# Opening a fused attention and expert kernel batch by batch: first pair's queries in two parts, loads of later folds held, fold 1 ahead of the first scores

## The chip, the cores and the metric

The kernel runs on one core of a Trainium2 chip. The metric is the device time of one execution in microseconds (us). Five engines work side by side, each on its own queue: TensorE (PE, its weight loads shown as PEld), VectorE (DVE), ScalarE (ACT), GpSimd (POOL) and SyncE (SP), which issues all loads and stores. They wait for each other by counting semaphores.

## What is computed

Two batches of 256 tokens of width 256 attend to a context of 512 rows of width 64, with 16 heads, and then pass through a layer of 64 experts of which each token uses 8, and a shared one. Cut to what matters:

```python
# x: (2, 256, 256), ctx: (2, 512, 64)
h = layernorm(x)
q_hk = (h @ Wq.T).reshape(b, s, 16, 128)
q_big = einsum('bshk,hkq->bshq', q_hk, w_kc_q)        # q = 192
kv_rope = ctx * cos + rotate_half(ctx) * sin          # each angle stands twice: repeat(cos(freqs), 2)
q_r = einsum('bshq,hqr->bhsr', q_big, W_qr)
k_r = einsum('bld,hdr->bhlr', kv_rope, W_kr)
attn = softmax(einsum('bhsr,bhlr->bhsl', q_r, k_r))
ctx_c = einsum('bhsl,bld->bhsd', attn, kv_rope)
x = x + tanh(g_xattn) * (einsum('bhsd,hkd->bshk', ctx_c, w_kc_kv).reshape(b, s, 2048) @ Wo.T)
h = layernorm(x)
x = x + tanh(g_ffn) * (sum over the 8 chosen experts of w_e * down_e(silu(gate_e(h)) * up_e(h)) + shared expert)
```

## The kernel before

**Folding.** The weights of each head are multiplied together first, so that the scores need only one product of the tokens with a folded matrix A. The heads go in eight pairs, t = 0 to 7, and the fold of pair f has steps that pass between engines: `fold_r` (TensorE, from the load r) and `copy_rT`; `fold_f` (from the load a) and `copy_F`; `fold_a`; and the split of the result into a rounded part and the rest, `fold_hi` on ACT and `fold_lo` on DVE. The copies are on DVE. Every matrix of the scores is split in this way into hi and lo, so that three matmuls in the fast format give the product almost at full precision. A ring of three slots holds the loads r, a and b.

**Head.** SP issues, in this order, r and a of fold 0, the two batches of x, `con` (identity, cosines, sines, and two stacked identities for the experts, 352 KB), ctx (both batches at once, 256 KB), r and a of folds 1 and 2, three small loads, and b of folds 0 to 2. DVE and ACT take the mean and deviation of x (`variances`, L338) and DVE norms the rows (`normed_rows`). TensorE transposes the four tiles of 128 tokens (`transpose_normed`), ACT and DVE split them (`split_nT_hi`, `split_nT_lo`). GpSimd applies the rotation to the context, three multiplies and two adds per batch (L307 to L314), TensorE transposes the keys (`transpose_keys`), and they are split (`K_split_hi`, `K_split_lo`). `queries(0)` multiplies A of pair 0 with all 512 tokens, six matmuls of 512 columns, and the result is split into Q (`q_hi` on ACT, `q_lo` on DVE, one instruction per head of the pair). `spin` are matmuls of zeros that fill waits of TensorE.

**Attention loop.** It runs over 32 units k = 4t + u, where u gives the batch (u // 2) and the head of the pair (u % 2). For each unit: `scores(k)` on TensorE (four matmuls of 512 columns), `row_max` on DVE, `exponentials` on ACT, `normalise` on DVE, `transposes` on TensorE two units later, `copy_probT` on ACT, and per batch `attend`. The folds and queries of the coming pairs stand in this loop at fixed places, written out by hand per engine. In the loop before, fold_f(1) stands behind the scores of unit 0, fold_a(1) behind those of unit 1, queries(1) and fold_r(2) behind the transposes of unit 2's turn, fold_f(2) behind the scores of unit 3 and fold_a(2) at the end of that turn. From unit 4 on the pattern repeats. Then follow the output projection, the routing, and 33 pairs of experts, for which ACT rounds and GpSimd splits the weights (L297).

Every instruction waits in its engine's queue, so the order written out per engine is the order of the work.

Of the kernel before, what the change touches and what calls it, by code (L numbers as in the profile page):

```python
# [15 lines left out]
P = 128  # L16
# [26 lines left out]
CI, CC, CS, CZ = 0, P, P + NL * DC, P + 2 * NL * DC  # L43
CONSTS = CZ + E
# [3 lines left out]
def gated_cross_attention_moe(nc, x, ctx, consts, gains, w_fold_r, w_fold_a, w_fold_b, gate_w, shared_gate1,  # L48
                              w_experts, routed, out):
    with ExitStack() as stack:  # L50
# [3 lines left out]
        def sem(name):  # L54
# [8 lines left out]
        con = sb("con", [P, CONSTS])  # L63
        gain_raw = sb("gain_raw", [P, 2])
# [72 lines left out]
        cos = con[:, CC:CC + NL * DC].rearrange("p (l d) -> p l d", l=NL)  # L137
        sin = con[:, CS:CS + NL * DC].rearrange("p (l d) -> p l d", l=NL)
        stacked = con[:, CZ:CZ + E]
# [9 lines left out]
        names = """zeros_made ctx_loaded con_loaded small_loaded out_stored  # L149
# [3 lines left out]
            q_made q_hi q_lo scored max_made exp_made inv_made normalised transposed probT_copied  # L153
# [9 lines left out]
        x_loaded = [sem(f"x_loaded{b}") for b in range(B)]  # L163
        w_rows_loaded = [sem(f"w_rows_loaded{i}") for i in range(RING)]
# [50 lines left out]
        def _(sp):  # L215
# [77 lines left out]
        def _(pool):  # L293
# [23 lines left out]
            pool.wait_ge(s["small_loaded"], 48)  # L317
# [12 lines left out]
        def _(act):  # L330
# [4 lines left out]
            for b in range(B):  # L335
# [5 lines left out]
            act.preload_act_table(ACT.Exp)  # L341
# [19 lines left out]
            def q_hi(t, h):  # L361
                act.wait_ge(s["q_made"], t + 1)
                copy(Q[t % 2][h][0:DC, :], bank[Q_BANK][DC * h:DC * h + DC, :], "q_hi")
# [29 lines left out]

            fold_hi(0)
            for tt in range(NT):
                split_nT_hi(tt, tt, "xT1", "xhi1")
            K_split_hi(0)
            q_hi(0, 0)
            q_hi(0, 1)
            K_split_hi(1)  # L400

            for k in range(ALL):
# [17 lines left out]
                if k == 3:  # L420
# [4 lines left out]
                if u and k >= 2:  # L425
                    copy_probT(k - 2)
                exponentials(k)
                if k == UNITS + 2:
                    act.wait_ge(s["small_loaded"], 48)
# [81 lines left out]
        def _(dve):  # L511
# [35 lines left out]
            def q_lo(t, h):  # L547
                hold("q_hi", 2 * t + h + 1)
# [64 lines left out]
            for k in range(ALL):  # L613
# [610 lines left out]
```

## Time and profile before

| | us |
|---|---|
| median of 3 runs (lowest, highest) | 298.91 (298.78, 298.94) |
| the profiled execution | 301.44 |
| its span, from first to last instruction | 299.7 |
| PE busy | 286.8 (96%) |
| PE weight loads busy | 235.2 (78%) |
| DVE busy | 227.6 (76%) |
| ACT busy | 151.9 (51%) |
| POOL busy | 67.6 (23%) |

The span is that of one profiled execution, which takes a little longer than the runs that are only timed. The mean granted clock of TensorE was 0.994 of full speed, 2.4 GHz. By the chain of work that ended last, PE carries 82% of the span, DVE 7%, ACT 4% and DMA 2%.

### The profile page before, as it was taken

Reading aid. Unit: us, or ns where it says so; the run is one execution under the profiler, and the core shown is the slowest. Engines: PE = TensorE matmul, PEld = TensorE weight load, DVE = VectorE, ACT = ScalarE, POOL = GpSimd, SP = SyncE. Lnnn points to the kernel's source line nnn. Section 1 sums busy time; section 2 is a strip of 40 time slices with the busy share of each in tenths; the row PEclk is TensorE's granted clock in tenths of the full one; section 3 lists DMA queues with packets and bytes.
Section 4 is the critical chain, followed back from the end, with each engine's and each line's share of the span. In section 5 each row is a group of like instructions: output and inputs, shape, how many; then the busy total and the mean of one; then the engine's idle time right before and its main releaser. Section 6 shows DMA issues by size and latency. Waiting matters only on the chain.

```text
span 299.7 us, 5303 instructions
## 1 busy us (share of the span) xinstructions
PE 286.8 (96%) x1864; PEld 235.2 (78%) x1864; DVE 227.6 (76%) x414; ACT 151.9 (51%) x305; POOL 67.6 (23%) x48
## 2 busy tenths in 40 slices
PE   7589999999999999899999899999999999999995
PEld 3456677777777777588888788888888888888895
DVE  2577787878787878655588988877877788877876
ACT  2447687878787878885437232333223332233310
POOL 0610000000000000222020334443444334443420
PEclk9889999999999999999999999999999999999999
DMA  7940121303131150031010545544555445545102
GB/s 241 302 100 3 38 92 25 104 15 112 26 103 21 39 198 2 0 107 53 2 52 5 152 148 172 167 130 153 164 174 145 148 155 166 174 128 163 45 1 70
DMA packets 14434, 30.69 MB, mean 102 GB/s; under 512 B 2192, under 2 KB 2960, under 8 KB 14416
## 3 DMA queue, kind: packets, MB, share of 16 engines
q1 hardware_dynamic: 14416, 30.45, 32.7%
q8 instruction: 11, 0.18, 0.2%
q14 instruction: 7, 0.06, 0.1%
HBM read 29.79 MB, written 0.66 MB: 102 GB/s over the span
## 4 chain that ended last, share of the span: by engine, by line
PE 82%; DVE 7%; ACT 4%; DMA 2%; issue 1%; POOL 1%; SPq 1%; DVEq 0%; POOLq 0%
PE twin L1025 30%; PE twin L1076 14%; PE twin L915 9%; PE twin L902 8%; PE twin L887 5%; PE twin L888 4%; PE twin L857 4%; PE twin L934 4%; DMA ctx_sb<-in_ctx 2%; ACT prob L372 2%; DVE nmax L601 2%; PE twin L825 1%; PE twin L808 1%; ACT probT L332 1%; DVE Q L549 1%
## 5 line engine op out<-in xcount | busy, mean ns | idle before, releaser
L297 POOL TENSOR_TENSOR ffn_lo<-ffn_raw,ffn_hi 128x768 fp32r<-128x768 f32 x33 | 60.9, 1846 | 181.9 <-ACT ffn_hi L332 181.9
L476 ACT ACTIVATE probT<-twin 128x512 f32<-128x512 f32 x32 | 19.1, 597 | 80.5 <-PE twin L1025 80.5
L1025 PE MATMUL twin<-nT_hi,ffn_hi 128*128 128x512 f32 (+1 forms) x144 | 54.5, 378 | 0.0
L1025 PE MATMUL twin<-nT_lo,ffn_hi 128*128 128x512 f32 (+1 forms) x144 | 54.2, 377 | 0.0
L1025 PE MATMUL twin<-nT_hi,ffn_lo 128*128 128x512 f32 (+1 forms) x144 | 54.2, 376 | 0.0
L1076 PE MATMUL twin<-ffn_hi,Q 128*128 128x256 f32 x264 | 51.7, 280 | 0.8 <-DVE Q L746 0.8
L739 DVE TENSOR_TENSOR prob<-probT 128x512 f32<-128x512 f32 x29 | 45.5, 1571 | 2.2
L601 DVE TENSOR_REDUCE nmax<-twin 128x2 f32<-128x1024 f32 x32 | 39.1, 1221 | 9.4 <-PE twin L888 8.7
L332 ACT ACTIVATE probT<-twin 128x1024 f32<-128x1024 f32 x32 | 33.0, 1030 | 26.2 <-PE twin L902 26.0
L372 ACT ACTIVATE prob<-twin,nmax 128x512 f32<-128x512 f32 x64 | 43.3, 688 | 5.3 <-DVE nmax L601 5.3
L1076 PEld LDWEIGHTS twin<-ffn_hi,Q 128*128 128x128 f32 x264 | 42.5, 188 | 2.7 <-DVE Q L746 1.0
L1076 PE MATMUL twin<-ffn_lo,Q 128*128 128x256 f32 x132 | 36.9, 279 | 0.0
L725 DVE TENSOR_TENSOR probT<-probT,twin 128x512 f32<-128x512 f32 x32 | 22.0, 687 | 17.2 <-PE twin L1025 16.7
L902 PE MATMUL twin<-con,prob 128*128 128x128 f32 x256 | 33.3, 273 | 0.9 <-DVE prob L610 0.9
L902 PEld LDWEIGHTS twin<-con,prob 128*128 128x128 f32 x256 | 29.2, 142 | 4.4 <-issue 1.2
L1025 PEld LDWEIGHTS twin<-nT_hi,ffn_lo 128*128 128x128 f32 x144 | 27.1, 188 | 5.4
L915 PE MATMUL twin<-probT,kv 128*64 128x256 f32 x256 | 31.2, 385 | 0.0
L1025 PEld LDWEIGHTS twin<-nT_hi,ffn_hi 128*128 128x128 f32 x144 | 27.1, 188 | 4.3
L332 ACT ACTIVATE ffn_hi<-ffn_raw 128x768 fp32r<-128x768 f32 x33 | 27.7, 841 | 5.2 <-PE twin L1076 5.2
L1025 PEld LDWEIGHTS twin<-nT_lo,ffn_hi 128*128 128x128 f32 x144 | 27.1, 188 | 4.1
L610 DVE TENSOR_SCALAR prob<-prob,rinv 128x512 f32<-128x512 f32 x64 | 28.5, 487 | 1.1
L887 PE MATMUL twin<-K_hi,Q 128*128 128x512 f32 x64 | 27.6, 432 | 0.5 <-DVE Q L549 0.3
(116 smaller groups left out, 385.6 us busy)
## 6 DMA issues: line engine op xcount, KB each, us to landing
ffn_raw<-in_w_experts SPq DMA_DIRECT2D x33, 384.0 KB, 3.4
probT<-routed SPq DMA_DIRECT2D x60, 128.0 KB, 2.9
raw_a<-in_w_fold_a SPq DMA_DIRECT2D x8, 320.0 KB, 4.2
raw_b<-in_w_fold_b SPq DMA_DIRECT2D x8, 320.0 KB, 3.3
ffn_raw<-in_w_fold_r SPq DMA_DIRECT2D x8, 288.0 KB, 4.0
x_sb<-in_x SPq DMA_DIRECT2D x2, 256.0 KB, 4.4
result<-normed SPq DMA_DIRECT2D x4, 128.0 KB, 1.8
con<-in_consts SPq DMA_DIRECT2D x1, 352.0 KB, 6.3
```

What stands on the lines that cost most here:

```text
L297: nc.gpsimd.tensor_tensor(ffn_lo[slot][:, :], ffn_raw[slot][:, :], ffn_hi[slot][:, :].bitcast(F32), ALU.subtract).then_inc(s["w_lo"], 1)
L332: nc.scalar.activation(dst, src, ACT.Copy).then_inc(s[done], 1)
L372: nc.scalar.activation(prob[k % PROBS][:, sc, :], score_pair(k)[:, sc, :], ACT.Exp, bias=nmax[:, i:i + 1], accum_out=rsum[:, i:i + 1]).the ...
L601: v.tensor_reduce(nmax[:, at_unit(k)], score_pair(k), AX, ALU.max, negate=True).then_inc(s["max_made"], 1)
L610: v.tensor_scalar(prob[k % PROBS][:, sc, :], prob[k % PROBS][:, sc, :], rinv[:, i:i + 1], None, ALU.mult).then_inc(s["normalised"], 1)
L725: v.tensor_tensor(gu[j % 2][:, :], act_g[j % 2][:, :], bank[2 + j % 2][:, :], ALU.mult).then_inc(s["gu_made"], 1)
L739: v.tensor_tensor(weighted[j % 2][:, :], gu[j % 2][:, :], w[:, :], ALU.mult).then_inc(s["weighted_made"], 1)
L887: mm(score_pair(k)[:, sc, :], Q[t % 2][h][:, rows_at(b, sc)], K_hi[:, b, :], start=True, stop=False)
L902: last = nc.tensor.transpose(twin[2][:, at:at + P], prob[k % PROBS][:, sc, c * P:(c + 1) * P], ident)
L915: last = mm(bank[CTX_BANK][DC * h:DC * h + DC, 0:S], kv[:, b * NL + c, 0, :], probT[b][h][:, c, :], start=(c == 0), stop=(c == NL - 1))
L1025: last = mm(dst[:, cols], w, y[:, c, cols], start=(n == 0), stop=(n == 3 * NC - 1))
L1076: last = mm(rows_of(tt), y[half][:, toks], w[slot][:, GU:FW], start=(first and n == 0 and tt % NS == 0), stop=(last_pair and n == 2), skip ...
```

## The change

- Loads: SP issues x of batch 0, r0, con, ctx of batch 0, a0, x of batch 1, ctx of batch 1, then waits until con has landed, and only then issues r and a of folds 1 and 2 and the rest. `con` holds each cosine and sine once (192 KB); GpSimd's multiplies read each angle for two neighbouring elements, by a repeated innermost index. The stacked identities are a load of their own. ctx has one semaphore per batch.
- First pair: `queries(0, b)` takes the 256 columns of one batch, with its own semaphores (`q0_made`, `q0_hi`, `q0_lo`), and ACT and DVE split Q per batch and head.
- Order: batch 0 of x is normed, transposed and split before anything of batch 1. `transpose_keys(1)` and `queries(0, 1)` stand behind the first scores; `fold_r(1)`, the transposes of batch 1 and `fold_f(1)` stand ahead of them. `copy_F(0)`, `copy_rT(1)` and `copy_F(1)` move from DVE to ACT. The load of ACT's Exp table moves from right behind the deviations to behind `copy_F(1)`.
- `queries(1)` goes ahead of the transposes of unit 0, its split one unit earlier, and the copy of unit 0's transposed probabilities behind the exponentials of unit 2.

```diff
+        cos = con[:, CC:CC + NL * DC // 2].rearrange("p (l i) -> p l i", l=NL)
+        sin = con[:, CS:CS + NL * DC // 2].rearrange("p (l i) -> p l i", l=NL)
+
+        def by_angle(rows):
+
+            return rows.rearrange("p l (i two) -> p l i two", two=2)
+
+        def both(angles):
+
+            return angles.unsqueeze(3).to_broadcast([P, NL, angles.shape[2], 2])
...
-            load_r(0)
-            load_a(0)
-            for b in range(B):
+            def load_x(b):
                 rows = slice(b * NS, (b + 1) * NS)
                 sp.dma_start(x_sb[:, rows, :], x[:, rows, :]).then_inc(x_loaded[b], 16)
+
+            def load_ctx(b):
+                sp.dma_start(ctx_sb[:, b, :, :], ctx[:, b, :, :]).then_inc(ctx_loaded[b], 16)
+
+            load_x(0)
+            load_r(0)
             sp.dma_start(con[:, :], consts).then_inc(s["con_loaded"], 16)
-            sp.dma_start(ctx_sb[:, :, :, :], ctx).then_inc(s["ctx_loaded"], 16)
+            load_ctx(0)
+            load_a(0)
+            load_x(1)
+            load_ctx(1)
+            sp.wait_ge(s["con_loaded"], 16)
             for f in range(1, SLOTS):
                 load_r(f)
                 load_a(f)
+            sp.dma_start(stacked[:, :], twice).then_inc(s["small_loaded"], 16)
...
             pool.wait_ge(s["con_loaded"], 16)
-            pool.wait_ge(s["ctx_loaded"], 16)
             for b in range(B):
                 rows = slice(b * NL, (b + 1) * NL)
-                combine(rot[:, rows, 0:half], ctx_sb[:, b, :, half:DC], sin[:, :, 0:half],
+                pool.wait_ge(ctx_loaded[b], 16)
+                combine(by_angle(rot[:, rows, 0:half]), by_angle(ctx_sb[:, b, :, half:DC]), both(sin[:, :, 0:half // 2]),
                         mult).then_inc(s["rope_part"], 1)
-                combine(rot[:, rows, half:DC], ctx_sb[:, b, :, 0:half], sin[:, :, half:DC],
+                combine(by_angle(rot[:, rows, half:DC]), by_angle(ctx_sb[:, b, :, 0:half]), both(sin[:, :, half // 2:half]),
                         mult).then_inc(s["rope_part"], 1)
-                combine(turned[:, rows, :], ctx_sb[:, b, :, :], cos, mult).then_inc(s["rope_part"], 1)
+                combine(by_angle(turned[:, rows, :]), by_angle(ctx_sb[:, b, :, :]), both(cos),
+                        mult).then_inc(s["rope_part"], 1)
...
+            def q0_hi(b, h):
+                act.wait_ge(s["q0_made"], b + 1)
+                cols = slice(b * S, (b + 1) * S)
+                copy(Q[0][h][0:DC, cols], bank[Q_BANK][DC * h:DC * h + DC, cols], "q0_hi")
...
+            deviation1(0)
+            for tt in range(NS):
+                split_nT_hi(tt, tt, "xT1", "xhi1")
+            copy_F(0)
             fold_hi(0)
-            for tt in range(NT):
+            deviation1(1)
+            K_split_hi(0)
+            q0_hi(0, 0)
+            q0_hi(0, 1)
+            copy_rT(1)
+            for tt in range(NS, NT):
                 split_nT_hi(tt, tt, "xT1", "xhi1")
-            K_split_hi(0)
-            q_hi(0, 0)
-            q_hi(0, 1)
+            copy_F(1)
+            act.preload_act_table(ACT.Exp)
             K_split_hi(1)
+            q0_hi(1, 0)
+            q0_hi(1, 1)
...
-                if k == 3:
+                if k == 2:
                     q_hi(1, 0)
                     q_hi(1, 1)
                 if u == 3 and t:
                     copy_ctx(t - 1, 1)
-                if u and k >= 2:
+                if u and k >= 3:
                     copy_probT(k - 2)
                 exponentials(k)
...
-                if u == 0 and k >= 2:
+                if k == 2 or u == 0 and k:
                     copy_probT(k - 2)
...
-            copy_rT(0)
+            def q0_lo(b, h):
+                hold("q0_hi", 2 * b + h + 1)
+                cols = slice(b * S, (b + 1) * S)
+                v.tensor_tensor(Q[0][h][DC:P, cols], bank[Q_BANK][DC * h:DC * h + DC, cols],
+                                Q[0][h][0:DC, cols].bitcast(F32), ALU.subtract).then_inc(s["q0_lo"], 1)
+
             dve.wait_ge(x_loaded[0], 16)
             variances(x_sb, range(0, NS), 1)
-            copy_F(0)
+            normed_rows(x_sb, 0, range(0, NS), 1)
+            copy_rT(0)
+            for tt in range(NS):
+                split_nT_lo(tt, tt, "xhi1", "xlo1")
             dve.wait_ge(x_loaded[1], 16)
             variances(x_sb, range(NS, NT), 1)
-            normed_rows(x_sb, 0, range(0, NS), 1)
+            fold_lo(0)
             normed_rows(x_sb, 1, range(NS, NT), 1)
-            for tt in range(NT):
+            K_split_lo(0)
+            q0_lo(0, 0)
+            q0_lo(0, 1)
+            for tt in range(NS, NT):
                 split_nT_lo(tt, tt, "xhi1", "xlo1")
-                if tt == 1:
-                    fold_lo(0)
-            K_split_lo(0)
-            q_lo(0, 0)
-            q_lo(0, 1)
-            copy_rT(1)
-            K_split_lo(1)
...
                 if k == 0:
-                    copy_F(1)
+                    K_split_lo(1)
+                    q0_lo(1, 0)
+                    q0_lo(1, 1)
                 if k == 1:
                     fold_lo(1)
-                if u == 2 and t and t + 1 < HP:
+                if u == 2 and t + 1 < HP:
                     q_lo(t + 1, 0)
                     q_lo(t + 1, 1)
                 if k == 3:
                     copy_F(2)
-                    q_lo(1, 0)
-                    q_lo(1, 1)
...
-            def queries(t):
+            def queries(t, b=None):
 
                 hold("A_hi_made", t + 1)
                 hold("A_lo_made", t + 1)
                 if t >= 2:
                     hold("B_lo", t - 1)
-                if t:
-                    hold("q_lo", NQ * t)
+                    hold("q_lo", NQ * (t - 1))
+                elif t == 1:
+                    hold("q0_lo", 2 * B)
+                else:
+                    hold("xlo1", NS * (b + 1))
+                cols = slice(0, TOK) if b is None else slice(b * S, (b + 1) * S)
                 hi, lo = A_hi[t % SLOTS], A_lo[t % SLOTS]
                 parts = [(hi, nT_hi, c) for c in range(NC)] + [(hi, nT_lo, c) for c in range(NC)] \
                     + [(lo, nT_hi, c) for c in range(NC)]
                 for n, (w, y, c) in enumerate(parts):
-                    last = mm(bank[Q_BANK][:, :], w[:, c, :], y[:, c, :], start=(n == 0), stop=(n == len(parts) - 1))
-                last.then_inc(s["q_made"], 1)
+                    last = mm(bank[Q_BANK][:, cols], w[:, c, :], y[:, c, cols], start=(n == 0),
+                              stop=(n == len(parts) - 1))
+                last.then_inc(s["q_made" if t else "q0_made"], 1)
...
             fold_r(0)
-            spin(3, P)
+            hold("con_loaded", 16)
+            for tt in range(NS):
+                transpose_normed(tt, tt, "norm1", "xT1")
             fold_f(0)
             spin(3, P)
             fold_a(0)
-            spin(2, P)
-            hold("con_loaded", 16)
-            for tt in range(NT):
+            spin(3, P)
+            transpose_keys(0)
+            queries(0, 0)
+            fold_r(1)
+            for tt in range(NS, NT):
                 transpose_normed(tt, tt, "norm1", "xT1")
-            spin(6, P)
-            transpose_keys(0)
-            hold("xlo1", NT)
-            queries(0)
-            fold_r(1)
-            transpose_keys(1)
+            fold_f(1)
 
             for k in range(ALL):
                 t, u = k // UNITS, k % UNITS
                 scores(k)
                 if k == 0:
-                    fold_f(1)
+                    transpose_keys(1)
+                    queries(0, 1)
                 if k == 1:
                     fold_a(1)
+                if k == 2:
+                    queries(1)
                 if k == 3:
                     fold_f(2)
                 if u == 3 and EARLY <= t + 2 < HP:
@@ -986,7 +1038,6 @@
                 if u == 1 and t and t + 1 < HP:
                     queries(t + 1)
                 if k == 2:
-                    queries(1)
                     fold_r(2)
                 if k == 3:
                     fold_a(2)
```

## Rows read from the trace of the kernel before

**Rows 1.** Stretches of the span: busy us per engine (instructions), granted TensorE clock, DMA share, GB/s
```profile
0.00:18.24 18.24, 13.28 (x71) 8.15 (x71) 7.33 (x26) 6.65 (x13) 6.10 (x14) 0.91 0.91 261
18.24:120.00 101.76, 99.58 (x699) 76.20 (x700) 82.30 (x161) 76.68 (x176) 0.53 (x1) 1.00 0.18 58
```

**Rows 2.** The chain that ended last, first 45 us: start us, us, what
```profile
0.74 0.40 SPq L219
...
3.08 6.84 DMA ctx_sb<-in_ctx
...
18.12 0.69 DVE Q L549
```

**Rows 3.** Stretches around TensorE's idle time, columns as in the first group
```profile
10.60:13.15 2.55, 0.00 (x1) 0.00 (x0) 1.59 (x5) 0.64 (x3) 2.47 (x5) 0.99 1.08 281
...
14.30:16.50 2.20, 2.20 (x6) 1.42 (x5) 0.69 (x1) 0.60 (x1) 1.75 (x3) 0.50 1.08 293
```

**Rows 4.** Loads asked one at a time, in issue order: KB, us to landing
```profile
ffn_raw<-in_w_fold_r SPq DMA_DIRECT2D x1, 288.0 KB, 3.1
...
x_sb<-in_x SPq DMA_DIRECT2D x1, 256.0 KB, 3.9
...
x_sb<-in_x SPq DMA_DIRECT2D x1, 256.0 KB, 4.9
...
con<-in_consts SPq DMA_DIRECT2D x1, 352.0 KB, 6.3
...
ffn_raw<-in_w_fold_r SPq DMA_DIRECT2D x1, 288.0 KB, 7.5
...
raw_a<-in_w_fold_a SPq DMA_DIRECT2D x1, 320.0 KB, 8.1
```

**Rows 5.** GpSimd in the head, timeline: start us, us, engine, line
```profile
10.07 0.46 POOL L307 TENSOR_TENSOR rot<-ctx_sb,con 128x128 f32<-128x128 f32 x1 [9.62 <-DMA ctx_sb<-in_ctx]
...
10.89 0.73 POOL L311 TENSOR_TENSOR turned<-ctx_sb,con 128x256 f32<-128x256 f32 x1
...
15.38 0.74 POOL L314 TENSOR_TENSOR kv<-turned,rot 128x256 f32<-128x256 f32 x1
```

**Rows 6.** Timeline, units 0 to 4: first scores, exponentials, a fold, scores of unit 4
```profile
18.24 0.47 PE L887 MATMUL twin<-K_hi,Q 128*128 128x512 f32 x1 [0.32 <-DVE Q L549]
...
20.90 0.69 ACT L372 ACTIVATE prob<-twin,nmax 128x512 f32<-128x512 f32 x1 [2.29 <-DVE nmax L601]
...
21.12 1.10 PE L825 MATMUL twin<-foldF,raw_a 128*128 128x64 f32 x8 [0.51 <-DVE foldF L528]
...
26.23 0.66 PE L808 MATMUL twin<-ffn_raw 96*64 96x128 f32 x8
...
30.46 0.48 PE L887 MATMUL twin<-K_hi,Q 128*128 128x512 f32 x1
```

**Rows 7.** Groups by line and shape: count, busy us, mean ns, idle before
```profile
L332 ACT ACTIVATE Q<-twin 64x512 fp32r<-64x512 f32 x16 | 9.4, 589 | 2.1 <-PE twin L857 1.9
...
L341 ACT ACT_TABLE_LOAD x1 | 1.3, 1283 | 0.0
...
L549 DVE TENSOR_TENSOR Q<-twin,Q 64x512 fp32r<-64x512 f32 x16 | 11.0, 689 | 2.2 <-ACT Q L332 1.8
...
L554 DVE TENSOR_TENSOR nT_lo<-twin,nT_hi 128x256 fp32r<-128x256 f32 x8 | 3.1, 417 | 1.1 <-ACT nT_hi L332 1.1
...
L566 DVE BATCH_NORM_STATS2 stats<-x_sb 128x6 f32<-128x256 f32 x4 | 1.5, 412 | 0.0
```

**Rows 8.** Timeline of TensorE, two neighbouring matmuls of 256 columns
```profile
290.40 0.28 PE L1025 MATMUL twin<-nT_hi,ffn_hi 128*128 128x256 f32 x1
290.52 0.28 PE L1025 MATMUL twin<-nT_lo,ffn_hi 128*128 128x256 f32 x1
```

**Rows 9.** Two DVE lines of the expert stage: ns least/median/most, first and last start
```profile
L739 DVE TENSOR_TENSOR prob<-probT x29: 693/1614/1935, 171.8 to 290.0; 128x512 f32<-128x512 f32 x29
...
L744 DVE CAST Q<-prob x32: 426/427/1811, 163.6 to 290.8; 128x512 fp32r<-128x512 f32 x32
```

More of the change, by code:

```diff
@@ L42, with gated_cross_attention_moe @@
 PROBS = 3
-CI, CC, CS, CZ = 0, P, P + NL * DC, P + 2 * NL * DC
-CONSTS = CZ + E
+CI, CC, CS = 0, P, P + NL * DC // 2
+CONSTS = CS + NL * DC // 2
 TAKEN = -3.0e38
-def gated_cross_attention_moe(nc, x, ctx, consts, gains, w_fold_r, w_fold_a, w_fold_b, gate_w, shared_gate1,
+def gated_cross_attention_moe(nc, x, ctx, consts, twice, gains, w_fold_r, w_fold_a, w_fold_b, gate_w, shared_gate1,
                               w_experts, routed, out):
@@ L63, in gated_cross_attention_moe @@
         con = sb("con", [P, CONSTS])
+        stacked = sb("stacked", [P, E])
         gain_raw = sb("gain_raw", [P, 2])
@@ L152, in gated_cross_attention_moe @@
             rT_made rT_copied F_made F_copied A_made A_hi_made A_lo_made B_made B_hi B_lo
-            q_made q_hi q_lo scored max_made exp_made inv_made normalised transposed probT_copied
+            q0_made q0_hi q0_lo q_made q_hi q_lo scored max_made exp_made inv_made normalised transposed probT_copied
             attended ctx_hi ctx_lo gain_done
@@ L163, in gated_cross_attention_moe @@
         x_loaded = [sem(f"x_loaded{b}") for b in range(B)]
+        ctx_loaded = [sem(f"ctx_loaded{b}") for b in range(B)]
         w_rows_loaded = [sem(f"w_rows_loaded{i}") for i in range(RING)]
@@ L332, in copy, with deviation1 @@
                 nc.scalar.activation(dst, src, ACT.Copy).then_inc(s[done], 1)
-            for b in range(B):
+            def deviation1(b):
                 rows = slice(b * NS, (b + 1) * NS)
@@ L339, in _, with copy_rT, copy_F @@
                                      bias=eps[:, 0:1]).then_inc(s["sd1"], 1)
-            act.preload_act_table(ACT.Exp)
+            def copy_rT(f):
+                act.wait_ge(s["rT_made"], f + 1)
+                copy(rT[:, :], bank[fold_bank(f)][:, 0:HK], "rT_copied")
+            def copy_F(f):
+                act.wait_ge(s["F_made"], f + 1)
+                copy(foldF[:, :], bank[fold_bank(f)][:, HK:HK + 2 * DC], "F_copied")
+            def q0_hi(b, h):
+                act.wait_ge(s["q0_made"], b + 1)
+                cols = slice(b * S, (b + 1) * S)
+                copy(Q[0][h][0:DC, cols], bank[Q_BANK][DC * h:DC * h + DC, cols], "q0_hi")
             def fold_hi(f):
@@ L361, in q_hi @@
             def q_hi(t, h):
[L362 removed]
+                act.wait_ge(s["q_made"], t)
                 copy(Q[t % 2][h][0:DC, :], bank[Q_BANK][DC * h:DC * h + DC, :], "q_hi")
@@ L547, in q_lo @@
             def q_lo(t, h):
-                hold("q_hi", 2 * t + h + 1)
+                hold("q_hi", 2 * (t - 1) + h + 1)
                 v.tensor_tensor(Q[t % 2][h][DC:P, :], bank[Q_BANK][DC * h:DC * h + DC, :],
@@ L802, in fold_r @@
                 if f >= EARLY:
-                    hold("q_lo", NQ * (f - 1 + 1))
+                    hold("q_lo", NQ * (f - 1))
                 for c in range(2):
@@ L832, in fold_b @@
                 if f == 0:
-                    hold("q_lo", 2 * NQ)
+                    hold("q_lo", NQ)
                 if f == HP - 2:
-                    hold("q_lo", NQ * HP)
+                    hold("q_lo", NQ * (HP - 1))
                 if EARLY <= f + 2 < HP:
@@ L883, in scores @@
                     hold("k_lo", b + 1)
-                if b == 0:
-                    hold("q_lo", NQ * t + NQ // 2 * (h + 1))
+                    hold("q0_lo", 2 * b + h + 1)
+                elif b == 0:
+                    hold("q_lo", NQ * (t - 1) + NQ // 2 * (h + 1))
                 for sc in range(NS):
@@ L923, in project @@
                 if tt < NS and pairs[0] == 0:
-                    hold("q_lo", NQ * HP)
+                    hold("q_lo", NQ * (HP - 1))
                     hold("B_lo", HP)
@@ L1086, in logits_back @@
                 for tt in range(b * NS, (b + 1) * NS):
-                    last = mm(bank[5][:, tt * E:(tt + 1) * E], logitT[:, tt * P:(tt + 1) * P], stacked,
+                    last = mm(bank[5][:, tt * E:(tt + 1) * E], logitT[:, tt * P:(tt + 1) * P], stacked[:, :],
                               start=True, stop=True)
@@ L1174 @@
     angle = np.arange(L, dtype=f32)[:, None] * freq[None, :]
-    cos = np.repeat(np.cos(angle), 2, axis=-1)
-    sin = np.repeat(np.sin(angle), 2, axis=-1)
-    sin = np.concatenate([-sin[:, :DC // 2], sin[:, DC // 2:]], axis=-1)
-    rows = lambda a: a.reshape(NL, P, DC).transpose(1, 0, 2).reshape(P, NL * DC)
-    consts = np.concatenate([np.eye(P, dtype=f32), rows(cos), rows(sin),
-                             np.concatenate([np.eye(E, dtype=f32)] * 2)], axis=1).astype(f32)
+    cos, sin = np.cos(angle), np.sin(angle)
+    sin = np.concatenate([-sin[:, :DC // 4], sin[:, DC // 4:]], axis=-1)
+    rows = lambda a: a.reshape(NL, P, DC // 2).transpose(1, 0, 2).reshape(P, NL * DC // 2)
+    consts = np.concatenate([np.eye(P, dtype=f32), rows(cos), rows(sin)], axis=1).astype(f32)
+    twice = np.concatenate([np.eye(E, dtype=f32)] * 2)
     x_in = x.reshape(NT, P, DIM).transpose(1, 0, 2)
@@ L1208 @@
     experts = np.concatenate([gu_all.reshape(NP, P, GU), dp_all], axis=2)
-    arrays = {"x": x_in, "ctx": ctx_in, "consts": consts, "gains": gains,
+    arrays = {"x": x_in, "ctx": ctx_in, "consts": consts, "twice": twice, "gains": gains,
               "w_fold_r": fq, "w_fold_a": fa, "w_fold_b": fb,
```

9 lines of the change are left out of this document (3 added, 6 removed).

## The prediction, made before the change was timed

> **What bounds the kernel now.** I read the page first: its table of engines has TensorE busy nearly throughout. The table by stretches then says where it is not: of the first 18.24 us it works 13.28, and in the attention stage behind it, 18.24 to 120 us, 99.58 of 101.76, while DVE works 82.30 there and ACT 76.68 [rows 1]. So from the first scores on TensorE is the bound, and a head that ends earlier moves all that follows. The chain of waits shows what sets the head: SP's sixth load, ctx, is issued at 3.08 and lands 6.84 later, at 9.92; then GpSimd's rope work, the key transposes, the queries, and the split of Q on DVE that starts at 18.12 [rows 2]. GpSimd starts at 10.07 and ends the second batch at 16.12 [rows 5]. The first scores start at 18.24, the first exponentials at 20.90, and the scores of unit 4, from which on both kernels issue the same order, at 30.46 [rows 6]. Two side effects: TensorE idles from 10.60 to 13.15, and in 14.30 to 16.50 its granted clock is 0.50, the 1.2 GHz level, just while the queries run [rows 3]. And the ctx load waits behind others: loads land by what is issued ahead of them, and r1, a1, r2 and a2 share the engines with it.
>
> **Deliveries.** From issue and time to landing (issues 0.47 apart, since the first is at 0.74 and the sixth at 3.08 [rows 2]) I get a curve of KB issued so far against landing: 288 KB at 3.84, 864 at 5.57, 1120 at 7.0, 1472 at 8.9, 1728 at 9.92, 2016 at 11.06, 2336 at 12.1 [rows 2, 4]. The new order is x0 (256), r0 (288), con (192, was 352), ctx0 (128), a0 (320), x1 (256), ctx1 (128), in sum 256, 544, 736, 864, 1184, 1440, 1568 KB. Read off the curve: x0 3.8, r0 4.6, con 5.2, ctx0 5.6, a0 7.4, x1 8.7, ctx1 9.3. SP's new wait on con ends at about 5.3, while 800 KB are still under way, so the engines never run dry; r1 (1856) lands at 10.4 and a1 (2176) at 11.6. Behind that wait stand r1 to b2 and all later loads of SP; the first is needed at 11. If the held loads no longer delay the others, x1 and ctx1 land up to 1.2 us sooner; I keep this as the good end.
>
> **The new head, step by step.** Durations: a split of 128x256 0.42 on DVE, and I take the same for ACT and for the halves of Q (64x256), which for 64x512 are 0.59 on ACT and 0.69 on DVE; statistics of a tile 0.41 [rows 7]; eight fold_r matmuls 0.66, eight fold_a 1.10 [rows 6]; 256-column matmuls 0.12 apart [rows 8], so six queries of a part take 0.9 and four 512-column scores, at twice the spacing and with a last one of 0.47 [rows 6], 1.2.
> Batch 0: x0 at 3.8, variance 1.0 (two statistics of 0.41 and the sums), square root 0.3 (an estimate, as short ACT instructions go), rows normed at 5.8 and 6.2, transposed by 6.8. fold_f(0) waits for a0, 7.4; copied by ACT 8.25; fold_a(0) to 9.4; A_hi 9.8; A_lo 10.2 (behind the variances of x1, 8.7 to 9.75). GpSimd starts at 5.7 instead of 10.07; at the old 3.03 per batch (10.07 to 16.12 for two [rows 5]) it ends at 8.75 and 12.35. Keys 9.7 to 10.35, queries(0,0) to 11.2 at full clock. ACT then has Q's halves by 12.0, DVE K_lo by 11.85 and the first q0_lo at 12.3. TensorE meanwhile does fold_r(1), transposes 2 and 3 and fold_f(1) (rT copied 12.3), to 13.0: that, and no longer Q, releases the first scores, at 13.0. It is 5.2 us before the old 18.24.
> What is given back: the second part has moved behind these scores. Keys(1) 14.1 to 14.7 (kv was ready at 12.35, so hidden by 1.7 us; without this cover each later us of GpSimd is one us of delay), K_hi(1) 15.3, queries(0,1) 15.5, its two ACT copies to 16.3. In ACT's order these stand ahead of the first exponentials, and row_max(0), done at 15.3, waits 1 us for them. The first exponentials start at 16.3 against 20.90: 4.6 ahead. The Exp table load, 1.28 [rows 7], lies at 13.4 to 14.7, in ACT's wait for keys(1), so it costs nothing; ahead of it lies copy_F(1), hidden too.
> Units 0 to 3 hold the same work otherwise. Queries(1) go ahead of transposes(0) and ACT copies its Q before exponentials(2), which delays probT(0) but takes the two q_lo of 0.69 off the stretch in front of normalise(2). Following DVE, ACT and TensorE unit by unit with these durations I have row_max(2) at about 19.4, exponentials(2) 21.4, fold_a(2) 25.1 and the scores of unit 4 at about 26.0, against 30.46: 4.4 to 4.7 ahead. New matmuls (six of 256 columns twice, instead of six of 512 once) are the same columns; the edits around them (stacked loaded by itself behind a2, counts of semaphores) add one small load that is first used past 120 us.
> **Sum:** 5.2 at the first scores, less 0.6 for what stands ahead of the first exponentials, less 0.1 in the units after: 4.5 us. The profiled execution (301.44 with its span of 299.7) would go to 296.9 with a span of 295.2; the median of the runs, 298.91, to 294.4. Bounds: 5.5 if x1 and a0 land early, 3.4 if they land 1.2 late, since a0 and x1 release A_lo and the whole queue behind it.
>
> **Unknown prices.** No row of before shows a GpSimd multiply whose angle is repeated over pairs (innermost 2, stride 0). Below: the old 0.46 and 0.73 [rows 5] (fewer bytes read gives no reason for less, since 128 and 256 elements differ by 0.27 whatever they hold). Above: nothing in the rows gives a ceiling; I take four times, at which the multiplies would be far above the 2.1 ns per element that these two rows differ by. I choose the old price, as the element count is the same. At 1.5 times (0.8 more per batch) kv ends at 9.6 and 14.0, still hidden; at twice, 10.4 and 15.7, it costs 1.7.
> DVE beside GpSimd: its multiply with two SBUF inputs takes 693 ns at least but 1614 in the middle, and its copy 427 in the middle but 1811 at most [rows 9], so some DVE instructions are held while GpSimd runs one. GpSimd's work now lies over the normalising of x and K_lo instead of over splits alone. Those read one SBUF tensor or PSUM, so I take nothing; above, two held for one GpSimd instruction of 0.73 each, 1.5 us on DVE of which 1.0 is slack before the exponentials.
> The Trainium skill, GPSIMD Engine Reference, section Key points, says GpSimd shares its SBUF interfaces with VectorE and collides with DVE instructions in a 2-port mode or with two SBUF inputs; by it the sum stays as it is if normed runs in the plain mode and loses about 0.5 if not. The trace agrees with it on the multiply and the copy.
>
> **Rivals.**
> 1. The repeated angles cost about twice. For it: an access never run here; against: the same elements. GpSimd's second end, 15.7, then releases keys(1): gain 2.8, 296.1.
> 2. GpSimd holds DVE in the head, up to 1.5 us on DVE. Gain 3.7, 295.2.
> 3. TensorE's clock falls in the new head. For it: it fell after an idle 2.55 us [rows 3]. Against: my longest new gap is 0.6 us. At half clock the queries, folds and scores between 10 and 14 cost some 1.2 more: 295.6. The Trainium skill, TensorE: Matmul & The Clock Gate, Part 1, says the throttled state is the default and activity lifts it; by it a head broken up by waits is at risk, and the fall in this trace agrees.
> 4. Slower: GpSimd pays for the repeated angles per pair and not per element. At four times, 1.65 per batch grows by 5.0; kv ends at 13.7 and 21.8, and keys(1) waits for it. The gain is gone when GpSimd's second batch ends near 18.5, that is at 3.1 more per batch (the multiplies at 2.9 times their price); at four times the first exponentials come at 24: 302.
> 5. No change: the lead is absorbed because a later stage is timed by something else, a load or GpSimd. Against: TensorE is at 98% to 120 us [rows 1] and its first expert weights land long before use. 298.9.
>
> **Numbers.** Forecast 0.64 (293.4 to 295.3), rival 1 0.11, rival 2 0.09, rival 3 0.09, rival 4 0.04, rival 5 0.03. The range 293.3 to 296.8 leaves out 4, 5 and the tail of 1. Change within 0.2% (0.6 us) is about what this kernel's measurement can't tell from none. Faster 0.92, same 0.04, slower 0.04.
>
> **What would show it.** con landing near 5.2 and GpSimd's first multiply near 5.7, in 0.46; first scores near 13.0; granted clock 1.00 in 9 to 18; first exponentials near 16.3; scores of unit 4 near 26.0; from there every stage as long as before. Wrong if GpSimd's multiplies are over 0.7 and 1.1, if TensorE waits for r1 or a1 (the load held), or if the lead at unit 4 isn't found at the end.

## The result, and the profile after

The change took the median of the compared executions from 299.68 us (12 of them, 298.78 to 301.62) to 298.48 us (12, 296.56 to 299.88): a ratio of 0.9948 [0.9924, 0.9973], about 1.5 us less by the ratio. The forecast was 294.4 with a range from 293.3 to 296.8, so in this comparison the kernel became faster, but by a third of what was forecast, and the time lies outside the range. The profiled execution of the changed kernel took 298.31 us with a span of 296.5; forecast were 296.9 and 295.2. Executions of one and the same program here differ by 3 to 4 us, and mostly sort by their mean granted clock, which follows when TensorE's clock rises and falls in the first 20 us.

The same two stretches as in [rows 1], of the changed kernel, and then the stretches in which its granted clock (the third number from the end) leaves 1.00:

```profile
0.00:18.24 18.24, 15.43 (x86) 10.85 (x86) 11.25 (x30) 9.20 (x21) 5.92 (x14) 0.91 0.90 255
18.24:120.00 101.76, 98.88 (x700) 75.77 (x702) 82.30 (x163) 78.25 (x180) 0.48 (x1) 1.00 0.18 58
...
7.00:8.00 1.00, 0.35 (x4) 0.37 (x5) 0.50 (x2) 0.00 (x0) 0.92 (x3) 1.00 0.90 246
9.00:10.00 1.00, 1.00 (x9) 1.00 (x8) 0.58 (x4) 0.03 (x1) 1.00 (x3) 0.53 1.05 253
10.00:11.00 1.00, 1.00 (x8) 0.82 (x5) 0.58 (x3) 0.54 (x2) 0.92 (x3) 0.50 1.06 237
11.00:12.00 1.00, 1.00 (x6) 1.00 (x6) 1.00 (x2) 0.60 (x1) 1.00 (x2) 0.50 1.09 229
12.00:13.00 1.00, 1.00 (x11) 0.65 (x10) 1.00 (x2) 0.41 (x2) 0.33 (x1) 0.76 1.10 276
```

In the first 18.24 us TensorE now works 15.43 instead of 13.28 us, partly because it has more to do there, as the change means it to, and partly because it works slower: from about 9.0 to 12.4 us its granted clock is 0.50, the 1.2 GHz level; ahead of that lies a stretch, 7 to 8 us, in which it worked 0.35 of 1 us, waiting for the load a0. The head as the timeline tells it (start us, us, engine, line, in brackets the idle time before and its releaser):

```profile
3.78 0.76 DVE L606 BATCH_NORM_STATS2 stats<-x_sb 128x6 f32<-128x256 f32 x2 [2.63 <-DMA x_sb<-in_x]
...
6.46 0.42 POOL L325 TENSOR_TENSOR rot<-ctx_sb,con 128x128 f32<-128x128 f32 x1 [6.00 <-DMA ctx_sb<-in_ctx]
...
7.22 0.67 POOL L329 TENSOR_TENSOR turned<-ctx_sb,con 128x256 f32<-128x256 f32 x1
...
7.64 0.46 PE L860 MATMUL twin<-raw_a,rT 128*128 128x128 f32 x2 [1.09 <-DMA raw_a<-in_w_fold_a]
...
8.47 1.46 PE L869 MATMUL twin<-foldF,raw_a 128*128 128x64 f32 x8 [0.20 <-ACT foldF L351]
8.61 0.75 DVE L606 BATCH_NORM_STATS2 stats<-x_sb 128x6 f32<-128x256 f32 x2 [1.11 <-DMA x_sb<-in_x]
...
10.91 0.77 PE L905 MATMUL twin<-nT_hi,A_hi 128*128 128x256 f32 x2
10.92 1.56 DVE L617 TENSOR_SCALAR normed<-x_sb,meanvar,rstd 128x256 f32<-128x256 f32 x2
...
11.55 0.78 POOL L333 TENSOR_TENSOR kv<-turned,rot 128x256 f32<-128x256 f32 x1
...
13.95 0.48 PE L937 MATMUL twin<-K_hi,Q 128*128 128x512 f32 x1
...
17.13 0.69 ACT L402 ACTIVATE prob<-twin,nmax 128x512 f32<-128x512 f32 x1
...
27.19 0.48 PE L937 MATMUL twin<-K_hi,Q 128*128 128x512 f32 x1
```

Against [rows 6]: first scores 13.95 instead of 18.24, first exponentials 17.13 instead of 20.90, scores of unit 4 27.19 instead of 30.46. The lead at unit 4, 3.27 us, is the whole difference of the spans: 299.7 less 296.5 is 3.2. This holds in all of this study: from the start of unit 4's scores to the end of the span it is 269.2 us before (299.7 less 30.46) and 269.3 after, and between 269.0 and 269.3 in the profile of every kernel below. So the profile of each experiment can be read at one number, the start of unit 4's scores.

### The profile page after: what moved, and what is told of

The parts are those of the page before. It is cut to its first block, busy times and chain, and to the rows that moved or that the text cites. A ratio compares the mean times of both kernels' runs of the same rounds, so it can differ in the third digit from the quotient of the medians.

```text
span 296.5 us, 5306 instructions
## 1 busy us (share of the span) xinstructions
PE 285.7 (96%) x1862; PEld 235.8 (80%) x1862; DVE 228.5 (77%) x413; ACT 153.4 (52%) x310; POOL 67.3 (23%) x48
## 4 chain that ended last, share of the span: by engine, by line
PE 84%; DVE 6%; ACT 5%; issue 2%; DMA 2%; SPq 1%; DVEq 0%
PE twin L1076 30%; PE twin L1127 15%; PE twin L965 9%; PE twin L952 8%; PE twin L937 5%; PE twin L984 4%; PE twin L938 4%; PE twin L905 3%; ACT prob L402 2%; PE twin L869 2%; DMA raw_a<-in_w_fold_a 2%; PE twin L852 1%; PE twin L885 1%; PE twin L860 1%; DVE nmax L645 1%
```

## The experiments

Each ratio is against the kernel before, run beside it on the same chip. "Filled" names the changed kernel with one added line of work on zeros, in the second experiment.

**Both kernels again, unchanged.** How steady are the two times, and does the clock fall each time?

> The kernel before, unchanged, for a second profile. Theory C (the clock is a draw): the granted clock of the head differs from execution to execution, so this profile need not have the 0.50 stretch at 13.15 to 16.5 of the first, and its span then is 1.0 to 2.5 below 299.7. Theory F (fixed): the same 0.50 stretch and a span within 0.3 of 299.7, and the timed gain of the change is small for another reason. Timed ratio 1.000 by both.

> The changed kernel, unchanged, for a second profile. Theory C: the half-clock stretch 9.0 to 12.4 of the first profile may lie elsewhere or be missing; spans between 295.0 and 298. Theory F: the same stretch and span 296.5 within 0.3. Timed ratio to before 0.995 by both.

Before again: 300.63 (298.48 to 301.15, 12), ratio 1.0017 [0.999, 1.0044]. After again: 299.22 (297.13 to 300.65, 12), 0.9984 [0.9958, 1.001]: this interval reaches 1 and overlaps the first, [0.9924, 0.9973], only from 0.9958 on, so the gain of the changed kernel is small and its size uncertain. In the profile of before again the clock is 0.50 from about 9 to past 15 us, in that of after again from 8.0 to past 14, nearly the whole new head:

```profile
6.93 0.46 PE L860 MATMUL twin<-raw_a,rT 128*128 128x128 f32 x2 [0.47 <-DMA raw_a<-in_w_fold_a]
...
27.69 0.48 PE L937 MATMUL twin<-K_hi,Q 128*128 128x512 f32 x1
...
8.00:10.00 2.00, 2.00 (x13) 2.00 (x13) 0.75 (x4) 0.38 (x2) 2.00 (x5) 0.50 1.02 270
10.00:12.00 2.00, 2.00 (x10) 1.71 (x8) 1.93 (x5) 0.78 (x3) 1.85 (x3) 0.50 1.04 246
12.00:14.00 2.00, 2.00 (x13) 1.56 (x13) 1.52 (x4) 1.14 (x4) 0.00 (x0) 0.50 1.08 372
```

In this profile a0 landed early, and TensorE waited for it only 0.47 us (and 0.37 ahead of the transposes), yet the clock was down by 8.0. So a fall does not need a wait of 1 us.

Sorted by their mean granted clock, the 31 executions of before that ran beside these two have medians of 298.87 (clock 0.998 or more, 10 of them), 300.16 (0.991 to 0.997, 16) and 300.83 (below, 5). The 24 of the changed kernel, from both comparisons: 296.56, 296.75, 297.13, 297.53 and three of 299.2 (0.998 or more), 298.13 (median of 5) and 299.40 (median of 12). So half of its executions lie in the lowest class, against 5 of these 31 before (and 4 of 12 in before again), and in four of the seven at full clock it reaches what was forecast for its profile.

**Work on zeros that keeps TensorE busy.** In before the six small fillers ahead of the key transposes are made longer; in the changed kernel four fillers of 512 columns stand in the wait for a0:

```diff
# before
-            spin(6, P)
+            spin(11, 512)
             transpose_keys(0)
# after ("filled")
                 transpose_normed(tt, tt, "norm1", "xT1")
+            spin(4, 512)
             fold_f(0)
```

> The kernel before with the six 128-column fillers ahead of transpose_keys(0) replaced by eleven of 512 columns (about 2.4 us), so that TensorE does not idle from 10.6 to 13.15. Theory C: the clock stays at 1.00 through the queries, which take 1.4 instead of 2.5; span 1.0 to 2.0 below 299.7, timed 0.3 to 0.8 below the kernel before and with less scatter. Theory F: the queries are covered or the time is not clock; timed within 0.2.

> The changed kernel with four fillers of 512 columns between the transposes of batch 0 and fold_f(0), in TensorE's wait of 1.1 us for load a0. Clock theory: the granted clock stays 1.00 from 9 to 12.4, fold_a(0) takes 1.1 instead of 1.46, keys and queries 1.5 us less together; first scores near 13.0 instead of 13.95, span near 295.5, timed 0.8 to 1.5 below the changed kernel. Rival (DVE and the loads set the head, not TensorE): the clock stays up but the first scores move by under 0.3, since K_lo on DVE ends at 13.08 either way.

Before filled: 299.63 (12), 0.9998 [0.9975, 1.0022]; its profile still shows 0.52 from 10 to 12 us. There the fillers started at half rate and ran until 14.7, while the first keys had been ready since 13.14, so they held up what they should have covered:

```profile
11.19 3.69 PE L944 MATMUL twin<-zeros 128*128 128x512 bf16 x11
12.42 0.72 POOL L314 TENSOR_TENSOR kv<-turned,rot 128x256 f32<-128x256 f32 x1
...
14.72 0.60 PE L869 MATMUL twin<-con,kv 128*128 128x128 f32 x4
```

After filled: 297.34 (296.98 to 300.74, 9), **0.9924 [0.9899, 0.995]**; eight of nine executions at a clock of 0.998 or more, all between 296.98 and 297.52. The ninth is the profiled one. There ctx0 and a0 landed late, TensorE waited 1.45 for a0 behind the fillers, and the clock fell after all. It shows what a late load and a fall cost together:

```profile
7.51 0.42 POOL L325 TENSOR_TENSOR rot<-ctx_sb,con 128x128 f32<-128x128 f32 x1 [7.06 <-DMA ctx_sb<-in_ctx]
8.82 0.46 PE L860 MATMUL twin<-raw_a,rT 128*128 128x128 f32 x2 [1.45 <-DMA raw_a<-in_w_fold_a]
...
29.66 0.48 PE L937 MATMUL twin<-K_hi,Q 128*128 128x512 f32 x1
...
11.00:13.00 2.00, 1.81 (x10) 1.45 (x8) 1.76 (x5) 0.95 (x3) 1.92 (x4) 0.51 1.08 276
13.00:15.00 2.00, 2.00 (x13) 1.45 (x13) 1.34 (x3) 1.04 (x3) 0.49 (x1) 0.50 1.05 390
15.00:18.00 3.00, 3.00 (x14) 2.51 (x12) 1.23 (x3) 2.33 (x4) 0.00 (x0) 0.52 0.82 223
```

Unit 4's scores start 2.5 us later than in the changed kernel's own profile, 1.2 of it because a0 came at 8.82 instead of 7.64, and the time is 3.4 above the median of the others.

**Before, kept at full clock.** This takes the stretch at 0.50 out of before, and so measures what [rows 3] were worth. Here the fillers end at 12.45, as the keys become ready at 12.50.

```diff
             fold_a(0)
-            spin(2, P)
+            spin(2, 512)
...
-            spin(6, P)
+            spin(9, 512)
             transpose_keys(0)
```

> The kernel before with two fillers of 512 columns behind fold_a(0) and nine ahead of transpose_keys(0), for a profile of its head at full clock. Clock theory: where the clock is 1.00 the head's queries take 1.4 instead of 2.5, the first scores come near 16.5 instead of 18.24, unit 4's scores near 28.5 to 29 instead of 30.46, span 297.0 to 297.5. Then the forecast's 4.5 us were counted against a start that the median execution of before doesn't have. Rival: first scores still near 18 at full clock, as the head is bound by ctx and GpSimd; then the missing gain is in the changed kernel.

299.25 (298.89 to 299.67, 10), 0.9981 [0.9955, 1.0006]. The profiled execution has a recorded clock of 1.00 throughout (its first eight fold_r matmuls, at 4.72, still take 1.09 us, as in the profile of before, where it is 1.12):

```profile
0.00:18.24 18.24, 15.79 (x83) 8.94 (x83) 9.72 (x29) 7.03 (x13) 6.16 (x14) 1.00 0.86 264
...
16.08 0.47 PE L887 MATMUL twin<-K_hi,Q 128*128 128x512 f32 x1
...
18.75 0.69 ACT L372 ACTIVATE prob<-twin,nmax 128x512 f32<-128x512 f32 x1 [1.89 <-DVE nmax L601]
...
28.29 0.48 PE L887 MATMUL twin<-K_hi,Q 128*128 128x512 f32 x1
```

Against [rows 6] the first scores, the first exponentials and unit 4's scores are all some 2.2 us earlier (18.24 to 16.08, 20.90 to 18.75, 30.46 to 28.29). GpSimd starts at 9.40 there instead of 10.07 [rows 5], as ctx landed sooner, so 0.67 of it is a load's and 1.5 the clock's. The profile of before had both in it. The median of its runs, 298.91, seems not to have had them: it equals the median of the executions at full clock (298.87 above), though the clocks of those three runs are not on record.

**GpSimd's second batch behind normed, in filled.** Is DVE held by GpSimd, and is that on the path?

```diff
                 pool.wait_ge(ctx_loaded[b], 16)
+                if b:
+                    pool.wait_ge(s["norm1"], NT)
```

> The filled version of the changed kernel, and GpSimd's multiplies of batch 1 wait until all rows are normed. Theory D (GpSimd holds DVE): the two normed instructions of batch 1 take 0.74 again instead of 1.16 to 1.56, K_lo(0) ends 0.4 to 0.8 sooner; GpSimd then ends near 14.6 and is still hidden; first scores 0.2 to 0.5 sooner in runs at full clock, timed 0.0 to 0.4 below the filled version's 297.34. Rival: the two are hidden behind TensorE's queue (fold_r(1), transposes, fold_f(1)), and the time stays within 0.2; if GpSimd's later end isn't covered, it is up to 0.5 slower.

297.72 (297.07 to 298.31, 6), 0.9923 [0.9897, 0.995]: the time of filled. The profile is the only one of the new head at full clock with no DVE instruction held:

```profile
5.52 0.67 PE L914 MATMUL twin<-con,normed 128*128 128x128 f32 x4
...
9.99 0.74 DVE L619 TENSOR_SCALAR normed<-x_sb,meanvar,rstd 128x256 f32<-128x256 f32 x2
...
10.87 0.43 POOL L327 TENSOR_TENSOR rot<-ctx_sb,con 128x128 f32<-128x128 f32 x1 [2.26 <-DVE normed L619]
...
12.35 0.47 PE L939 MATMUL twin<-K_hi,Q 128*128 128x512 f32 x1
...
13.87 0.66 PE L920 MATMUL twin<-con,kv 128*128 128x128 f32 x4 [0.35 <-POOL kv L335]
...
16.09 0.69 ACT L404 ACTIVATE prob<-twin,nmax 128x512 f32<-128x512 f32 x1
...
25.98 0.48 PE L939 MATMUL twin<-K_hi,Q 128*128 128x512 f32 x1
```

The two instructions of normed for batch 1 take 0.74 instead of 1.56 us (1.16 and 1.26 in the two profiles below at a recorded clock of 1.00). In exchange GpSimd ends at 13.8, and the second keys wait 0.35 for it. The span is 295.3, and unit 4's scores start at 25.98.

**No hold of SP on con, in filled.**

```diff
             load_ctx(1)
-            sp.wait_ge(s["con_loaded"], 16)
             for f in range(1, SLOTS):
```

> The filled version without SP's wait on con: the loads of folds 1 and 2 are issued at once behind ctx1. Theory H (the later loads delay the earlier ones): x1 and ctx1 land 0.5 to 1.5 us later than in the changed kernel (8.6), the clock drops more often, timed 0.5 to 1.5 slower than the filled version. Rival, as the forecast's curve has it: loads land by what stands ahead of them only; x1 stays at 8.7, r1 and a1 land sooner, timed within 0.2 of the filled version.

297.66 (297.14 to 298.15, 6), 0.9919 [0.9893, 0.9945]: no difference from filled that these times can tell. In the profile the loads land rather late:

```profile
8.28 0.46 PE L859 MATMUL twin<-raw_a,rT 128*128 128x128 f32 x2 [0.68 <-DMA raw_a<-in_w_fold_a]
...
10.06 0.43 POOL L324 TENSOR_TENSOR rot<-ctx_sb,con 128x128 f32<-128x128 f32 x1 [1.03 <-DMA ctx_sb<-in_ctx]
...
26.80 0.48 PE L936 MATMUL twin<-K_hi,Q 128*128 128x512 f32 x1
```

GpSimd waits 1.03 for ctx1, for which it never waited more than 0.43 in the other profiles of the new order, save the one above where it waited by design. But with the hold in place a0 came at 6.93 to 8.82 in the profiles of this study, and x1's statistics started at 7.78 to 9.63 (here 9.53). So one profile does not show that the hold moves these two loads, and in time it is worth nothing measurable.

**Exponentials 0 ahead of Q's second part, in filled.** The forecast had 1 us of the first exponentials' wait as given back here.

```diff
# ACT
-            q0_hi(1, 0)
-            q0_hi(1, 1)
...
                 exponentials(k)
+                if k == 0:
+                    q0_hi(1, 0)
+                    q0_hi(1, 1)
# DVE
                     K_split_lo(1)
+                if k == 1:
                     q0_lo(1, 0)
                     q0_lo(1, 1)
-                if k == 1:
                     fold_lo(1)
```

> The filled version with the first exponentials ahead of the two copies of Q's second part on ACT, and on DVE the two q0_lo of that part behind row_max(1). The forecast's term: row_max(0) waits some 0.7 to 1.0 for these copies. If that term is on the path, unit 4's scores start 0.3 to 0.8 sooner and the time falls by as much. Rival: the copies only move into the path of scores(2), which need Q's second part, and the time stays within 0.2 or grows by up to 0.5.

297.98 (297.51 to 298.78, 7), 0.9932 [0.9909, 0.9956]. No gain.

```profile
13.06 0.48 PE L938 MATMUL twin<-K_hi,Q 128*128 128x512 f32 x1
...
15.53 0.69 ACT L402 ACTIVATE prob<-twin,nmax 128x512 f32<-128x512 f32 x1
...
18.16 0.47 PE L938 MATMUL twin<-K_hi,Q 128*128 128x512 f32 x1 [1.02 <-DVE Q L624]
...
26.51 0.48 PE L938 MATMUL twin<-K_hi,Q 128*128 128x512 f32 x1
```

The first exponentials come 2.47 us after the first scores, instead of 3.18 in the changed kernel's own profile (13.95 to 17.13). But the third scores now wait 1.02 for DVE's half of Q, and from first scores to unit 4 it is 13.45 us against 13.24. The wait has moved, not gone.

**The loads alone, and the order alone.** Before with the new loads and halved angles; and filled with the old order of loads and no hold.

```diff
# the loads alone, in before
-            load_r(0)
-            load_a(0)
+            load_x(0)
+            load_r(0)
...
+            load_ctx(0)
+            load_a(0)
+            load_x(1)
+            load_ctx(1)
+            sp.wait_ge(s["con_loaded"], 16)
...
# the order alone, in filled
+            load_r(0)
+            load_a(0)
             load_x(0)
-            load_r(0)
+            load_x(1)
             sp.dma_start(con[:, :], consts).then_inc(s["con_loaded"], 16)
             load_ctx(0)
-            load_a(0)
-            load_x(1)
             load_ctx(1)
-            sp.wait_ge(s["con_loaded"], 16)
```

> The kernel before with the new loads alone: the new order of SP with its wait on con, halved angles, ctx per batch, stacked by itself; the order of TensorE, DVE and ACT as before. Theory S (the order by batch carries the gain): GpSimd ends near 12 instead of 16.1, but a0 now lands near 7.5 and x1 near 8.6, so that the four transposes end near 11.5; at the same clock within 0.6 of the kernel before. Rival L (the loads carry it): first scores 1.5 to 2 us sooner, timed 1.3 or more below before at the same clock.

> The filled version with the loads in the order of before (r0, a0, x0, x1, con, ctx0, ctx1, then r1 on with no wait), con still halved. Theory: the order of engines needs x0 and con early; x0 lands at 5.6 and con near 8.0, so the first transposes start 2.2 us later and ctx0 near 8.5 instead of 5.7; a0 and x1 are 2 sooner. First scores near 14.5, timed 0.8 to 1.8 above the filled version. Rival: TensorE's queue behind fold_a(0) is the bound, and a0's landing at 4.7 instead of 7.6 makes up for it: within 0.3.

The loads alone: 300.58 (298.99 to 301.89, 12), 1.0031 [1.001, 1.0053], slightly slower. In its profile GpSimd starts at 6.02 and ends at 12.08, but the first scores start at 15.88, for the queries still take all of x and A at once; and 7 of its 12 executions have a granted clock below 0.991. This profile is of the fastest of the twelve, 298.99, and does not stand for the median. Its unit 4 starts at 28.08, level with before at full clock (28.29), though its own clock is 0.52 from 8 to 10 us, so the loads may be worth something that these times hide:

```profile
28.08 0.48 PE L906 MATMUL twin<-K_hi,Q 128*128 128x512 f32 x1
```

The order alone: 300.4 (298.58 to 302.71, 10), 1.0009 [0.9974, 1.0043], nothing: x0's statistics start at 6.10 there instead of 3.78, and the first scores at 17.92 (in a profile in which TensorE ran at half rate until about 17, so part of that is the clock's). In these times neither part gives a gain by itself; how much of that is the clock's is not separated.

**Filled again, and the changed kernel with no fillers at its start.**

```diff
             hold("zeros_made", 1)
-            spin(8, 512)
             fold_r(0)
```

> The filled version of the changed kernel once more, for a profile at full clock. Clock theory: span 295.2 to 295.7, as the forecast's 295.2, first scores 13.0 to 13.5, exponentials 16.0 to 16.5, unit 4's scores near 26.3; 297.3 timed. Rival: unit 4's scores later than 26.8 even so, since the loads a0 and x1 or the held DVE rows cost more than forecast.

> The changed kernel without the eight warm-up fillers at its start. Clock theory: TensorE works at half rate for most of the head (matmuls of 512 columns 0.43 apart instead of 0.23), whatever the granted clock in the records says of the time before its first change; first scores near 15 to 15.5, timed 299.3 to 300, 2 to 3 above the full-clock executions of the changed kernel. Rival: the head waits for loads and DVE, half rate costs under 0.7: 297.5 to 298.5.

Filled again: 297.59 (296.7 to 298.92, 4), **0.9891 [0.9849, 0.9933]**. No fillers: 299.02 (298.34 to 300.1, 10), 0.9949 [0.9929, 0.9969], the time of the changed kernel itself. Its profile tells something of the record of the clock:

```profile
6.49 1.12 PE L912 MATMUL twin<-con,normed 128*128 128x128 f32 x4
...
8.77 1.97 PE L869 MATMUL twin<-foldF,raw_a 128*128 128x64 f32 x8
...
15.23 0.47 PE L937 MATMUL twin<-K_hi,Q 128*128 128x512 f32 x1
...
8.00:10.00 2.00, 1.95 (x11) 1.62 (x10) 1.43 (x6) 0.31 (x2) 1.94 (x4) 1.00 1.03 269
```

The stretch is given as clock 1.00, yet the four transposes take 1.12 us and the eight fold matmuls 1.97, against 0.67 in the profile with GpSimd's wait and 1.10 in [rows 6]. TensorE runs at half rate until about 14.7 us, and the record shows nothing of it. The profile of filled again is of this kind too: its four fillers take 1.91 us, and 1.03 in the profile with GpSimd's wait:

```profile
7.01 1.91 PE L994 MATMUL twin<-zeros 128*128 128x512 bf16 x4
```

The three executions of 299.2 us at a mean clock of 0.998 or more, above, look like it by their times: a late first rise would then cost as much as a fall. No profile of these three exists, so this is not shown.

## Why the prediction was wrong

**The step that failed is the last: "the median of the runs, 298.91, to 294.4".** The 4.5 us of the sum were counted from the profiled execution, [rows 6], whose queries ran at half clock [rows 3]. The experiment on before at full clock finds 2.17 us less at unit 4 (30.46 less 28.29), 1.5 of it the clock's and 0.67 a later landing of ctx. The median of 298.91 was 2.5 below the 301.44 of the profiled execution, and level with the executions at full clock, and this gap should have been read together with [rows 3]. At full clock on both sides the profiles are 28.29 less 25.98 apart, that is 2.3 us at unit 4 (297.3 to 295.3: 2.0 of span). These are two single profiles, each with its own landings, and the second is of filled with GpSimd's wait; the timed executions of the changed kernel itself give 298.9 less 296.6 to 297.5: 1.4 to 2.3. The forecast for the profiled execution, 296.9, is where those executions lie. So of the 4.1 us between the forecast 294.4 and the measured 298.48, 2.5 is this step (296.9 less 294.4), and the other 1.6 is that the median execution does not reach 296.9: the second miss.

**The second miss: the clock falls in the new head too** (rival 3, given 0.09). The forecast held against it that no new gap is longer than 0.6 us. TensorE waited 1.09 for a0, and the clock then fell at 9.0; but in after again its waits were 0.37 and 0.47, within the 0.6, and the clock fell at 8.0. So the gap was longer than forecast, and short gaps were no protection either. Fold_a took 1.46 instead of 1.10, the keys 1.06 instead of 0.61, the queries 1.55 (10.91 to 12.46) instead of 0.9. The rival's price, 1.2, is what the profile shows: 27.19 against the 26.0 of the forecast. But it is no rare case: only 4 of 24 executions stayed below 297.6 us. What the filler does stands on more: with work in the wait for a0, 31 of the 32 executions of filled and its three variants with the new loads have a mean clock of 0.998 or more, and 29 take less than 298.4 us; without it these are 7 and 8 of 24. That it is idle time round that wait which brings the fall on is thereby likely; how much of it is needed, no run here shows. The Trainium skill, TensorE: Matmul & The Clock Gate, Part 1, has throttled as the default and says that the same kernel warms up sooner or later from run to run; the traces agree, as the eight fold_r matmuls at the start take 0.99 us in one profile of the changed kernel and 0.66 in the other. Work in the gap gave 297.34 and 297.59.

**Deliveries.** Forecast and profile: x0 3.8 and 3.78, con 5.2 and about 5.1, a0 7.4 and 7.6, x1 8.7 and 8.6. Other profiles of the same loads have a0 from 6.93 to 8.82, that is up to 0.5 earlier and 1.4 later than the curve has it. ctx0 was 0.8 late (GpSimd starts at 6.46, not 5.7), with no effect, as the second batch ends at 12.33 (forecast 12.35).

**GpSimd's repeated angles.** 0.42 and 0.67 us, against the 0.46 and 0.73 of [rows 5]: the old price, or a little less. Rivals 1 and 4 fall. (At four times, rival 4's second end would be 22.3 by its own terms, not 21.8, and the bound of 3.4 gives 295.5, where the band has 295.3; nothing hangs on either.)

**GpSimd holds DVE** (rival 2): the mechanism is there, 1.16 to 1.56 for the two normed of batch 1 instead of 0.74. "Those read one SBUF tensor or PSUM, so I take nothing" was wrong: it is 0.4 to 0.8 on DVE. The Trainium skill, GPSIMD Engine Reference, Key points, names contention for instructions in a 2-port mode or with two SBUF inputs. The hold on normed agrees with it if normed runs in such a mode, which no run here shows. It is not on the path: taking it away left the time at 0.9923 against filled's 0.9924, and the first scores start 5.28 us after fold_f(0) begins on a0 there (7.07), against 5.27 and 5.38 in the two profiles in which normed is held (7.79 and 8.28).

**The order of the head.** Forecast 13.0, 16.3 and 26.0 for first scores, first exponentials and unit 4; 12.35, 16.09 and 25.98 in the profile with GpSimd's wait, 13.95, 17.13 and 27.19 in the changed kernel's own. That 25.98 meets 26.0 so closely is in part luck: a0 was 0.3 early there, and the keys' wait for GpSimd took back some of that. With a0 at 7.79 and 8.28 and the clock recorded at 1.00, unit 4 starts at 26.51 and 26.80. The way from first scores to first exponentials was sized rightly (3.3; measured 3.2 in the changed kernel), but it isn't one ACT wait to be removed: moved, it came back at the third scores.

**The lead absorbed later** (rival 5): refuted by the constant 269.0 to 269.3.

## What to carry to other kernels

Before a gain read in a profile is set against the median of the runs, take out of the profile what those runs don't have: a profiled execution 2.5 us above the median, with a stretch at half clock in it, is one finding. A head that a change fills with short waits must be judged with the clock as a part of it: here falls came after waits of 0.47, 1.09 and 1.45 us, and with work in the wait for a0 the mean clock stayed at 0.998 or more in 31 of 32 executions. Size such fillers by the wait: those that ran 1.6 us past it in before filled gained nothing. And read the clock twice, in its record and in the durations of one kind of matmul.

## What the runs showed that was not expected

- Four 512-column matmuls in the wait for a0, work that computes nothing, gave at least as much as they added to: 0.9924 [0.9899, 0.995] and 0.9891 [0.9849, 0.9933] with them, 0.9948 and 0.9984 without. Filled is the fastest kernel of the study (with GpSimd's wait or without the hold it is level with it).
- The granted clock reads 1.00 while matmuls take 1.97 us that take 1.10 at the full rate, in profiles in which the first rise comes late.
- The eight fillers of 512 columns at the kernel's start can be left out with no loss in the median (0.9949 against 0.9948), though all ten executions then lie between 298.34 and 300.1 and none at 296.6 to 297.5: this fits fillers that help those executions in which the clock rises early, but the two kernels were not run side by side.
- Left open: what decides between an early first rise, a late one and a fall. No kernel here makes it the same in each execution: filled and its variants with the new loads keep the mean clock at 0.998 or more in 31 of 32, but that count holds late rises too, as filled again shows (298.92).
